# A graph kernel's second pair sweep: the skewed scores read back in four bands of rows

**Trace summary.** How to read it: one execution, slowest core, us unless ns; L and a number is a source line. 1 busy time by engine, 2 the same in 40 slices (tenths; PEclk the granted TensorE clock), 3 DMA queues, 4 the chain that set the end, 5 groups by cost and what they waited for, 6 DMA issues and landing times.

```text
span 2547.9 us, 51307 instructions
## 1 busy us (share of the span) xinstructions
PE 2041.4 (80%) x15325; PEld 921.8 (36%) x15336; DVE 2352.7 (92%) x3881; ACT 2265.3 (89%) x2868; POOL 1581.9 (62%) x1450
## 2 busy tenths in 40 slices
PE   3787786777777777777777777768999989989778
PEld 3666665222222222222222222223444444444378
DVE  5999998899999999999999999988998989989767
ACT  2889997899999999999999999968888888888678
POOL 4566776999999999999999999901011100111155
PEclk8999999899999999999999999989999999999989
DMA  3011100544444444444444444489998989989541
GB/s 106 24 36 31 31 29 16 205 173 182 181 179 179 178 180 181 181 181 179 179 179 188 179 179 179 181 309 333 332 332 308 326 326 324 332 311 333 208 132 48
DMA packets 160648, 488.36 MB, mean 192 GB/s; under 512 B 19008, under 2 KB 44672, under 8 KB 160448
## 3 DMA queue, kind: packets, MB, share of 16 engines
q1 hardware_dynamic: 153296, 474.02, 50.0%
q0 software_dynamic: 4688, 12.83, 1.4%
q10 hardware_dynamic: 2592, 0.66, 0.1%
HBM read 252.32 MB, written 235.13 MB: 191 GB/s over the span
## 4 chain that ended last, share of the span: by engine, by line
ACT 36%; issue 22%; PE 17%; DVE 11%; DMA 10%; POOL 2%; ACTq 1%; DVEq 1%; SPq 0%
ACT YG L777 14%; ACT ARENA L766 13%; PE PSUM L1093 6%; PE PSUM L1036 5%; DMA STATS<-skew 4%; DVE ARENA L1244 4%; DMA skew<-HT 4%; ACT YG L766 3%; ACT ARENA L789 2%; DMA MN<-masks 2%; DVE SM L1401 1%; ACT YG L805 1%; ACT SM L828 1%; PE PSUM L1165 1%; PE PSUM L1174 1%
## 5 line engine op out<-in xcount | busy, mean ns | idle before, releaser
L614 POOL TENSOR_TENSOR ARENA<-HT 128x2048 f32<-128x2048 f32 x256 | 921.4, 3626 | 52.8 <-PE PSUM L1052 52.3
L1052 PE MATMUL PSUM<-ARENA,W1T 128*64 128x512 f32 x3072 | 724.9, 603 | 212.8 <-ACT YG L777 205.0
L766 ACT ACTIVATE ARENA<-ARENA 128x2048 f32<-128x2048 f32 x384 | 885.6, 2575 | 6.4 <-POOL ARENA L614 6.4
L1401 DVE BATCH_NORM_STATS2 SM<-PSUM 128x6 f32<-128x512 f32 x1024 | 645.5, 685 | 15.5 <-PE PSUM L1052 11.0
L777 ACT ACTIVATE YG<-PSUM 128x1024 f32<-128x1024 f32 x320 | 539.1, 1685 | 1.9 <-DMA kept<-YG 1.8
L1052 PEld LDWEIGHTS PSUM<-ARENA,W1T 128*64 128x64 f32 x3072 | 190.8, 136 | 741.0 <-issue 628.7
L1388 DVE TENSOR_TENSOR ARENA<-HT,PSUM 128x2048 f32<-128x2048 f32 x128 | 291.0, 2274 | 0.0
L1052 PE MATMUL PSUM<-YG,W1T 128*64 128x512 f32 x1024 | 245.6, 600 | 53.7 <-ACT YG L777 53.7
L636 POOL DMA_DIRECT2D skew<-HT x32 | 17.8, 557 | 425.6 <-ACT HT L837 425.6
L766 ACT ACTIVATE YG<-YG 128x2048 f32<-128x2048 f32 x128 | 281.0, 2583 | 0.0
L614 POOL TENSOR_TENSOR YG<-HT 128x2048 f32<-128x2048 f32 x64 | 231.7, 3620 | 0.0
(11 more groups left out here) (253 smaller groups left out, 4013.2 us busy)
## 6 DMA issues: line engine op xcount, KB each, us to landing
kept<-YG SPq DMA_DIRECT2D x416, 512.0 KB, 2.7
MN<-kept SPq DMA_DIRECT2D x224, 512.0 KB, 5.7
ARENA<-kept SPq DMA_DIRECT2D x192, 512.0 KB, 5.8
ARENA<-in_adj_dram SPq DMA_DIRECT2D x32, 256.0 KB, 2.7
STATS<-skew POOLq DMA_DIRECT2D x32, 256.0 KB, 6.1
resid<-YG SPq DMA_DIRECT2D x32, 128.0 KB, 1.7
masks<-MN SPq DMA_DIRECT2D x1, 4096.0 KB, 11.2
H<-masks SPq DMA_DIRECT2D x32, 128.0 KB, 4.7
```

The lines of the kernel that those rows point to most:

```text
L614: pool.tensor_tensor(pairs(PD[k % RING]), ahead(b, k), here(b, k), ALU.subtract).then_inc(diff_pool, 1)
L766: act.activation(PD[k % RING], PD[k % RING], ACT.Abs).then_inc(abs_a, 1)
L1052: ins = pe.matmul(lane(phase, k)[half * MID:(half + 1) * MID, c * 512:(c + 1) * 512], W1T[:, :], split[:, 2 * c:2 * c + 2, half, :], start ...
L1401: ins = dve.bn_stats(BNS[:, k * 12 + i * 6:k * 12 + i * 6 + 6], lane(phase, k)[:, i * 512:(i + 1) * 512])
```

**Starting point.**

| | us |
|---|---|
| median of 3 runs | 2553.98 (2550.31 to 2555.29) |
| the profiled execution | 2549.67 |
| its span in the trace | 2547.9 |
| VectorE busy | 2352.7 (92%) |
| ScalarE busy | 2265.3 (89%) |
| TensorE matmul busy | 2041.4 (80%) |
| GpSimd busy | 1581.9 (62%) |

**Task.**

```python
D = jnp.abs(x[:, :, None, :] - x[:, None, :, :])
h = jnp.einsum('bijc,oc->bijo', D, W1) + b1
h = (h - m) / jnp.sqrt(v + EPS) * g1 + be1      # m, v: mean, variance over all pairs of all matrices
h = _leaky(h)
s = jnp.einsum('bijo,uo->biju', h, W2)[..., 0] + b2[0]
s = jnp.where(A_init > 0, s, NEG)
A = jax.nn.softmax(s, axis=-1)
y = jnp.einsum('bij,bjc->bic', A, x)
```

**Modification.** The one readback of all 128 rows and 256 columns of both halves becomes four, each of 32 rows and of the 160 columns that those rows reach, with the semaphore's counts raised to match. The rest of `U` keeps its zeros.

```diff
+BANDS = 4
+BAND_ROWS = P // BANDS
+BAND = HALF + BAND_ROWS
...
-            sp.wait_ge(u_in, 16 * B)
+            sp.wait_ge(u_in, 16 * BANDS * B)
...
-                pool.dma_start(U[:, :, :], skew[:, :, :].rearrange("t p j -> p t j")).then_inc(u_in, 16)
+                for g in range(BANDS):
+                    rows, cols = slice(g * BAND_ROWS, (g + 1) * BAND_ROWS), slice(g * BAND_ROWS, g * BAND_ROWS + BAND)
+                    pool.dma_start(U[rows, :, cols], skew[:, rows, cols].rearrange("t p j -> p t j")).then_inc(u_in, 16)
...
-                    pe.wait_ge(u_in, (b + 1) * 16)
+                    pe.wait_ge(u_in, (b + 1) * 16 * BANDS)
```

**Outcome.** The kernel now needs 0.94% more time.

The changed kernel takes 2577.3 us (median, 2575.72 to 2578.36) against 2553.49 us for the kernel before: a ratio of 1.0094 with an interval of 1.0077 to 1.0112, so it is slower, by some 24 us. Its profiled execution has a span of 2575.9 us against 2547.9.

What follows compares the result with a forecast made beforehand. The prediction took TensorE's waits for the readback in the second pair sweep as the bound: 0.6 us sooner over 17 waits is 10 us, less about a third given back, 7 us off 2554, so 2547 us, range 2534 to 2568.

Steps and rivals of the forecast that it cites:

- What bounds the kernel there: Second pair sweep: TensorE's transposes wait for the readback in about every second matrix, 17 waits, 20.5 us in all.
- how the 7 us of a readback are made up: Readback's 7.05 us: 0.72 issue, some 2 fixed, 4.3 moving; by bytes the moving falls to 2.7 us.
- the late last issue: On GpSimd the last pieces are handed over 1.2 us later, the first 0.24 earlier; landing still taken 0.6 us sooner.
- The size of an issue: GpSimd's readback issues: 64 pieces take about 0.48 us, so four issues take 1.9 us.
- What other waits give back: Other waits of the sweep's loop give back about a third of the 10 us gained over 17 waits, leaving 7 us.
- The other side: Each of four transfers waits its own turn; readback lands 1.2 us later in 17 matrices, about 2574 us; slower chance 0.28.

**Why the prediction was wrong.**

The prediction was 2547 us, faster, with a range up to 2568; the kernel took 2577.3 us. The main cause is that TensorE now waits for the last of four transfers that GpSimd issues one after the other: the last is issued 1.63 us after the first and then takes its own time to land. (Matrices are counted from 0, means are over numbers 2 to 29; TensorE had waited for the readback mostly in the even ones.) With the old readback unchanged and three transfers of 2 KB behind it, all waited for, the kernel took 2575.13 us, a ratio of 1.0093 against the change's 1.0094; with the same three not waited for it took 2551.85 us, a ratio of 0.9996.

- **What bounds the kernel there: right.** The prediction took the readback to stand on the chain of waits in about every second matrix. Whatever made the landing later or earlier moved the end the same way, down to 2543.69 us with one transfer of 160 columns (the other columns left out) and up to 2629.28 us with one transfer issued some 3.5 us later in those matrices. That the readback is in time in the other matrices held before the change only: with it TensorE waited in nine odd matrices in place of three, 13.3 us in place of 4.5.
- **The step that failed: how the 7 us of a readback are made up.** The prediction took 0.7 us of issue, 2 us fixed and 4.3 us of moving, and let the saved bytes shorten the moving by up to 1.6 us. No run shows the 2 us or the 4.3 for it. In the trace of the kernel before, over the even matrices, the packets of the readback begin to move 3.82 us after the issue on average, move for 1.97 us, and the completion follows 0.46 us later. So the moving that fewer bytes could shorten is 1.97 us, not 4.3. One transfer of 160 columns landed 6.19 us after its issue against 6.25; its kernel took 8 us less, but its issue also came 0.30 us sooner after the scores were copied out, and no run shows that the bytes did that.
- **The other half of the same step: the late last issue was put at nothing.** The prediction worked out that the last pieces are handed over 1.2 us later, but both ends of its estimate, 1.8 and 0.24 us sooner, count from the earlier first piece and leave the late last one out. In the even matrices, with landings and packets taken in order, each of the four began to move 3.7 to 3.9 us after its own issue and landed 5.3 to 5.7 us after it, so the fourth did not make up for its issue: all had landed 7.31 us after the first issue in place of 6.25. The saved bytes are in this sum already: four transfers of all columns had landed after 8.14 us, and that kernel took 2598.7 us.
- **The size of an issue: too small.** By the slope between 128 and 256 pieces, 64 pieces were to take 0.48 us; they took 0.551, so the last issue began 1.63 us after the first and ended about 1.5 us later than the one issue before, not 1.2. Issues of 32 pieces still took 0.50 us: at these sizes the cost is nearly all per issue.
- **What other waits give back: the wrong sign.** The prediction let other waits give back a third of a gain. The span moved by more than the wait, not by less: the wait grew from 23.3 to 44.8 us, and on top TensorE ran 34.1 us at 1.2 GHz in place of 13.7 us, half of which, 10.2 us, is an estimate of the lost work. The two come to 31.7 us beside the 28.0 us that the span grew by.
- **The other side was named, with a time of 2574 us and a chance of 0.28 for slower.** Its reason, the late last issue, is what the runs show, though not in full: in the even matrices the last issue came 1.63 us after the first, and the last landing 1.06 us later than before. That its time is near the measured one is partly luck: it was 17 waits of 1.2 us without the clock, where the 24 waits grew by 21.5 us in all, 8.8 of them in the odd matrices that it held to be in time, and the clock took its share. The range ended below that time, which was too narrow for a case held to be that likely.

The Trainium skill says in "DMA: Bandwidth & Descriptors", section "Rules for kernel authors", that two transfers to disjoint halves of the partitions aren't worth it, as both use the same engines. The runs agree that it isn't worth it: two of 64 rows took 2577.24 us against 2551.86 for one. The same page of the Trainium skill puts a transfer from GpSimd, in "Anatomy of one DMA — SWDGE (gpsimd) path", at a constant of about 2 us and a part that grows with the bytes. Where no reloads run any more, in the sweep's last matrix, the four transfers of 40 KB, landings taken in order, agree with 1.92 to 1.94 us each; beside reloads that keep the DMA engines about 90% busy even 2 KB took 5.4 us and the last 40 KB 5.7, over twice the Trainium skill's constant, and the measurement decides. In "TensorE: Matmul & The Clock Gate", section "HAM oscillation — how this bites in real kernels", the Trainium skill shows a matmul kernel in which waits for DMAs let the clock fall again and again; the kernels of this case agree, from 0 us at 1.2 GHz where the wait was 18.0 us to 78.5 us where it was 83.4.

**What to carry to other kernels.**

Before a transfer is split to save bytes, read from its packets how much of its time is moving: what lies between the issue and the first packet was paid by each part here (3.7 to 3.9 us in the even matrices), and whoever waits for all parts waits for the last issue plus its landing. A split may pay where a consumer can begin on the first part; that was not tried. One that waits for all of them can gain only out of the time in which the bytes move, 1.97 of 6.25 us here. A wait on TensorE can cost more than its own length where the clock falls behind it: in the five slower kernels the span grew by 1.2 to 1.7 times the added wait.

**What the runs showed of the hardware that was not expected.**

- With 304 to 322 GB/s moving, mostly reloads, a transfer of 2 KB took nearly as long to land as one of 40 KB: in the even matrices, after its own issue, the last of a split took 5.4 us with 2 KB, 5.7 with 40 KB, 6.5 with 64 KB and 6.7 with 96 KB, and a single one of 256 KB 6.25. In the kernel before, the sweep's last readback, behind the last reloads, took 3.01 us.
- The row pieces travel in larger packets: 64 of 4096 bytes for 256 KB, each 159 ns in the median, and 16 of 2560 bytes for each transfer of 32 rows, each 104 ns. There a narrower row made the packets smaller, not fewer; the one transfer of 160 columns went as 48, 32 of 4480 bytes and 16 of 1280.
- A power on GpSimd of 2 elements per partition took 0.69 to 3.63 us in the second sweep, 0.7 us where it stands in the last stage. Why was not tried; it is no yardstick for a delay.
- Time at the lower clock rose with the waits, though not in strict order, through eight kernels (0, 13.7, 17.1, 27.3, 34.1, 37.5, 51.2 and 78.5 us for waits of 18.0, 23.3, 26.7, 41.0, 44.8, 39.7, 55.5 and 83.4 us). No run held the clock and changed the wait, so this is a relation, not a proof.
